# Attention values written to their block diagonal from PSUM, keys in fp32, output bias on GpSimd

### Which function is being tuned?

```python
x = x + tanh(g_xattn[0]) * attention0(layernorm(x), ctx, mask over queries)
x = x + tanh(g_ffn[0])   * moe(layernorm(x))          # 8 experts, top 2, and a shared one
x = x + tanh(g_xattn[1]) * block1(layernorm(x), ctx)  # attention, layernorm, GELU FFN, layernorm
x = x + tanh(g_ffn[1])   * ternary_ffn(layernorm(x))

# an attention:
Q, K, V = split_heads(q @ Wq + bq, k @ Wk + bk, v @ Wv + bv)
scores = where(masked, -inf, Q @ K.T / sqrt(16))
out = softmax(scores) @ V
return merge_heads(out) @ Wp + bp
```

### What was edited?

The context has 80 rows for a head where it had 78, split into a main part of 64 and a tail of 16. Two heads' main parts fill 128 partitions, and the tails of all eight heads fill another 128. ScalarE writes the main values from PSUM to their places, VectorE the tails (multiplied by a mask of heads); the transfers for values are gone. The context's tail columns are repeated in the input, so that the value product leaves the tail rows on the partitions that need them. The exponential is made in two instructions, main and tail. Keys are made by plain fp32 products of the raw weights in place of three fp32r products. The value bias, carried through the output weights, and the output bias are folded once for each stage, and GpSimd adds the result to x (first stage) or to the kept query (second stage). The order in the engines' bodies is changed around these. Cut to its core:

```diff
 CTX = 77
-CTXP = CTX + 1
+MAIN, TAIL = 64, 16
+CTXP = MAIN + TAIL
 ...
-    ctx = np.zeros((BATCH, P, KC, CTXP), np.float32)
+    ctx = np.zeros((BATCH, P, KC, P), np.float32)
     ctx[..., :CTX] = i["ctx_1024"].transpose(0, 2, 1).reshape(BATCH, KC, P, CTX).transpose(0, 2, 1, 3)
+    ctx[..., CTXP:] = np.tile(ctx[..., MAIN:CTXP], (P - CTXP) // TAIL)
     moe = []
     for w1, w3, w2 in [[i[f"L0_ffn_sw{n}"] for n in (1, 3, 2)]] + [[i[f"L0_ffn_w{n}"][e] for n in (1, 3, 2)] for e in range(EXPERTS)]:
 ...
-            def keys_values(b):
+            def keys(b):
                 dve.wait_ge(a.k_round, b.count + 1)
-                after(dve, a.v_spread[b.z], 16 * PIECES * (b.half + a.base // 2))
                 for m in range(KC):
-                    dve.scalar_tensor_tensor(a.k_parts[b.z][:, 1, m, :], a.misc[:, m * CTXP:(m + 1) * CTXP],
-                                             cols[:, a.bk + m:a.bk + m + 1],
-                                             a.k_parts[b.z][:, 0, m, :].bitcast(F32), ALU.add, ALU.subtract)
-                dve.tensor_tensor(a.v[b.z][:, :, 0:HD],
-                                  a.misc[0:CTXP, DIM:2 * DIM].rearrange("p (h n) -> p h n", n=HD),
-                                  a.bv[:].rearrange("p (h n) -> p h n", n=HD),
-                                  ALU.add).then_inc(a.kv_done, 1)
+                    last = dve.scalar_tensor_tensor(a.k_parts[b.z][:, 1, m, :], a.misc[:, m * CTXP:(m + 1) * CTXP],
+                                                    cols[:, a.bk + m:a.bk + m + 1],
+                                                    a.k_parts[b.z][:, 0, m, :].bitcast(F32), ALU.add, ALU.subtract)
+                last.then_inc(a.k_split, 1)
+
+            def value_tails(b):
+                after(dve, a.pv_ps, UNITS * (b.count - 1))
+                tails = a.misc[MAIN:P, DIM:2 * DIM].rearrange("p (m h n) -> p m h n", m=KC, n=HD)
+                for half in range(2):
+                    heads = slice(half * HPC // 2, (half + 1) * HPC // 2)
+                    last = dve.tensor_tensor(a.v_diagonal[b.z][half * MAIN:half * MAIN + MAIN, :, 1, heads, 0:HD], tails[:, :, heads, :],
+                                             headmask[MAIN:P, HPC // 2:].unsqueeze(1).unsqueeze(3).broadcast_to([MAIN, KC, HPC // 2, HD]),
+                                             ALU.mult)
+                last.then_inc(a.v_tail, 1)
 
 ...
                 u = UNITS * b.count + j
                 s, mx = scores_and_max(j)
                 dve.wait_ge(a.max_done, u + 1)
-                after(dve, a.pt_ps, u - 1)
-                dve.tensor_tensor(a.prob[j % 2].rearrange("p (c h) n -> p c h n", c=2), s,
+                after(dve, a.exp_done, u - 1)
+                dve.tensor_tensor(a.prob[j % 2][:].rearrange("p (c h) n -> p c h n", c=2), s,
                                   mx.unsqueeze(3).broadcast_to([P, 2, HPC // 2, CTXP]),
 ...
                 else:
                     kept = z_kept[:, bass.ds(BT * b.n, BT), :]
-                    dve.wait_ge(a.ln_kept, b.n + 1)
+                    dve.wait_ge(a.ln_kept, b.count + 1)
                     dve.tensor_tensor(kept, y, kept, ALU.add).then_inc(a.y_done, 1)
 
-            def clear_values(z):
 ...
+            def clear_diagonals():
+                dve.memset(a.v_diagonal[0][:], 0.0)
+                dve.memset(a.v_diagonal[1][:], 0.0).then_inc(a.cleared, 1)
+                for z in range(2):
+                    dve.memset(a.kd[z][:].bitcast(F32), 0.0).then_inc(a.cleared, 1)
+
+            def ones_of_values():
+
+                dve.wait_ge(a.cleared, 4 * a.stage + 1)
+                for z in range(2):
+                    for h in range(2):
+                        dve.memset(a.v_diagonal[z][h * MAIN:(h + 1) * MAIN, :, 0, h::2, HD:], 1.0)
+                    last = dve.tensor_copy(a.v_diagonal[z][:, :, 1, :, HD:],
+                                           headmask[:].unsqueeze(1).unsqueeze(3).broadcast_to([P, KC, HPC, VW - HD]))
+                last.then_inc(a.v_ones, 1)
+
+            def bias_of_output():
+
+                dve.wait_ge(a.bias_step, 4 * a.stage + 2)
+                dve.tensor_tensor(a.bias[:], a.bias_bank, a.bias[:], ALU.add).then_inc(a.bias_step, 1)
+                if a.stage == 0:
+                    dve.wait_ge(a.bias_step, 3)
+                    dve.tensor_scalar(a.bias[:], a.bias[:], gates[:, 0:1], None, ALU.mult).then_inc(a.bias_step, 1)
 
 ...
 
             def body(b, behind, ahead):
                 score_max(b, 0)
+                less_max(b, 0)
                 score_max(b, 1)
-                less_max(b, 0)
+                if behind:
+                    normalise(b.last(), 2)
                 less_max(b, 1)
                 if a.stage == 1 and not behind:
                     add_rows(second)
 ...
                     ln_aggregate(second)
                 if ahead:
                     ln_apply(b.next())
-                if behind:
-                    normalise(b.last(), 2)
-                if ahead:
-                    keys_values(b.next())
+                    keys(b.next())
+                    value_tails(b.next())
                 if behind:
                     normalise(b.last(), 3)
                 if ahead:
 ...
                 less_max(b, 2)
                 if behind:
                     o_residue(b.last())
+                if ahead > 1:
+                    ln_stats(b.next().next())
                 if ahead:
                     q_residue(b.next())
                 score_max(b, 3)
+                normalise(b, 1)
                 less_max(b, 3)
-                if ahead > 1:
-                    ln_stats(b.next().next())
-                normalise(b, 1)
+                if behind:
+                    residual(b.last())
                 if ahead > 1:
                     ln_aggregate(b.next().next())
-                if behind:
-                    residual(b.last())
 
             paired_blocks(dve, BATCH, body, a.base, 3)
 ...
+            def values(b):
+
+                act.wait_ge(a.k_split, b.count + 1)
+                after(act, a.pv_ps, UNITS * (b.count - 1))
+                if isinstance(b.n, int):
+                    act.wait_ge(a.v_ones, a.stage + 1)
+                main = a.misc[0:MAIN, DIM:2 * DIM].rearrange("p (m c h n) -> p m c h n", m=KC, h=2, n=HD)
+                for h in range(2):
+                    last = act.activation(a.v_diagonal[b.z][h * MAIN:(h + 1) * MAIN, :, 0, h::2, 0:HD], main[:, :, :, h, :], ACT.Copy)
+                last.then_inc(a.v_main, 1)
 ...
             def exponential(b, j):
                 act.wait_ge(a.scores_read, UNITS * b.count + j + 1)
-                act.activation(a.prob[j % 2], a.prob[j % 2], ACT.Exp,
+                after(act, a.pt_ps, UNITS * b.count + j - 1)
+                main, tail = a.pairs[j % 2][:, 0:PC - 1, :], a.pairs[j % 2][:, PC - 1, :]
+                act.activation(main.rearrange("p c (h n) -> p (c h) n", h=2), a.prob[j % 2][:, :, 0:MAIN], ACT.Exp, scale=HD ** -0.5)
+                act.activation(tail.rearrange("p (h n) -> p h n", n=TAIL), a.prob[j % 2][:, :, MAIN:], ACT.Exp,
                                scale=HD ** -0.5).then_inc(a.exp_done, 1)
 ...
             q_rounded(first)
-            if a.stage == 1:
-                query_kept(first)
 
             def body(b, behind, ahead):
                 if behind:
                     transposed(b.last(), 3)
                 exponential(b, 0)
+                if ahead:
+                    keys_rounded(b.next())
                 exponential(b, 1)
-                if ahead:
-                    keys_rounded(b.next())
                 transposed(b, 0)
+                if ahead:
+                    values(b.next())
                 mask_laid(b, 2)
                 if ahead:
                     x_rounded(b.next())
+                transposed(b, 1)
                 mask_laid(b, 3)
 ...
-            WQ, WK, WV, WP = range(4)
+            WQ, WV, WP = range(3)
+            RAW_K, RAW_P = 1, 3
 
             def keys_values(b):
                 pe.wait_ge(a.ctx_split, b.count + 1)
                 after(pe, a.y_done, b.count - 1)
                 for m in range(KC):
-                    product(pe, a.misc[:, m * CTXP:(m + 1) * CTXP],
-                            [(a.w_hi[:, WK, k, m * P:(m + 1) * P], a.w_lo[:, WK, k, m * P:(m + 1) * P],
-                              a.ctx_hi[b.z][:, k, :], a.ctx_lo[b.z][:, k, :]) for k in range(KC)])
-                product(pe, a.misc[0:CTXP, DIM:2 * DIM],
+                    for k in range(KC):
+                        pe.matmul(a.misc[:, m * CTXP:(m + 1) * CTXP], a.w_raw[:, RAW_K, k * DIM + m * P:k * DIM + (m + 1) * P],
+                                  a.ctx[b.z][:, k, 0:CTXP], start=k == 0, stop=k == KC - 1)
+                product(pe, a.misc[:, DIM:2 * DIM],
                         [(a.ctx_hi[b.z][:, k, :], a.ctx_lo[b.z][:, k, :], a.w_hi[:, WV, k, :], a.w_lo[:, WV, k, :])
```

(151 more changed lines are left out.)

81 lines of the change are left out of this document (41 added, 40 removed).

### What did one profiled run look like?

One profiled execution on the slowest core, in us unless ns is written; L12 is line 12 of the kernel. 1 busy time (PEld: TensorE's weight loads), 2 busy tenths in 40 slices (PEclk: granted clock), 3 DMA queues, 4 the chain that ended last, 5 costly groups with the idle time before them and its releaser, 6 DMA issues. The chain is left out here.

```text
span 1502.2 us, 27612 instructions
## 1 busy us (share of the span) xinstructions
PE 1283.4 (85%) x8876; PEld 1188.4 (79%) x8877; DVE 947.2 (63%) x2057; ACT 710.7 (47%) x1239; POOL 594.7 (40%) x696
## 2 busy tenths in 40 slices
PE   5899999969512999999965999999878999979998
PEld 5889899969412988888855999999867888868877
DVE  4666676758601543333345877777668878788886
ACT  3555555632100334444433666666434444546664
POOL 4122222217574001111125655553034545457776
PEclk9999999985755999999986999999889999989999
DMA  3222222232121022323223334332020000000001
GB/s 87 74 74 74 74 74 74 66 85 57 58 104 70 1 76 85 84 84 84 84 77 57 60 58 65 56 53 40 12 99 1 0 0 0 1 8 29 21 21 35
DMA packets 128538, 81.18 MB, mean 54 GB/s; under 512 B 70474, under 2 KB 120934, under 8 KB 128230
## 3 DMA queue, kind: packets, MB, share of 16 engines
q1 hardware_dynamic: 113968, 60.12, 15.5%
q0 software_dynamic: 11904, 16.82, 5.5%
q10 hardware_dynamic: 2614, 3.57, 0.8%
HBM read 40.94 MB, written 31.53 MB: 48 GB/s over the span
## 5 line engine op out<-in xcount | busy, mean ns | idle before, releaser
L706 PEld LDWEIGHTS PSUM<-s_a_v_diagonal,s_a_prob_t 128*128 128x128 f32 x1280 | 160.4, 195 | 35.5 <-DMA s_a_v_diagonal<-s_a_v 27.4
L706 PE MATMUL PSUM<-s_a_v_diagonal,s_a_prob_t 128*128 128x54 f32 (+2 forms) x1280 | 163.5, 277 | 28.5 <-DMA s_a_v_diagonal<-s_a_v 25.3
L1122 POOL TENSOR_TENSOR s_m_x_hi<-s_m_bias,s_ones 128x128 fp32r<-128x128 f32 x72 | 28.7, 399 | 261.2 <-PE PSUM L1495 185.5
L1640 POOL TENSOR_TENSOR s_f_h_lo<-s_f_h,s_f_h_hi 128x512 fp32r<-128x512 f32 x64 | 86.7, 1363 | 111.9 <-ACT s_f_h_hi L1607 111.8
L582 ACT ACTIVATE s_a_prob_t<-PSUM 128x640 f32<-128x640 f32 x128 | 89.9, 702 | 79.2 <-PE PSUM L692 77.8
L1360 DVE TENSOR_TENSOR s_m_h<-PSUM,s_m_h 128x256 f32<-128x256 f32 x72 | 30.6, 425 | 139.9 <-ACT s_m_h L1166 139.9
L408 DVE TENSOR_REDUCE s_a_row_max<-PSUM 128x8 f32<-128x624 f32 x128 | 102.7, 803 | 25.1 <-PE PSUM L637 21.4
L817 POOL DMA_INDIRECT s_x<-sorted_y,s_slots x60 | 94.2, 1570 | 48.6 <-DMA s_x<-sorted_y,s_slots 33.1
L566 ACT ACTIVATE s_a_prob<-s_a_prob 128x624 f32<-128x624 f32 x128 | 92.4, 724 | 23.6 <-DVE s_a_prob L415 19.3
L415 DVE TENSOR_TENSOR s_a_prob<-PSUM,s_a_row_max 128x624 f32<-128x624 f32 x128 | 100.0, 802 | 2.2
L692 PE MATMUL PSUM<-s_ident,s_a_prob 128*128 128x128 f32 x640 | 92.6, 276 | 2.0 <-ACT s_a_prob L566 2.0
(11 more groups left out here) (295 smaller groups left out, 4384.8 us busy)
## 6 DMA issues: line engine op xcount, KB each, us to landing
s_m_xn<-sorted_x SPq DMA_DIRECT2D x12, 771.0 KB, 5.5
sorted_y<-s_m_xn SPq DMA_DIRECT2D x11, 768.0 KB, 7.0
sorted_x<-s_zeros SPq DMA_DIRECT2D x16, 514.0 KB, 4.2
s_a_kd<-s_a_k_parts SPq DMA_DIRECT2D x256, 19.5 KB
s_x<-x SPq DMA_DIRECT2D x16, 256.0 KB, 3.6
s_moe_raw<-moe_w SPq DMA_DIRECT2D x16, 256.0 KB
y<-s_x SPq DMA_DIRECT2D x16, 256.0 KB, 2.1
s_late_raw<-moe_w SPq DMA_DIRECT2D x11, 256.0 KB, 2.7
```

The costliest lines, as they stand in the source:

```text
L706: last = pe.matmul(a.o_ps[:, first:first + heads, :], a.prob_t[j % 2][:, c, :], a.v_diagonal[b.z][:, j // BT, at:at + heads * VW].rearrang ...
L1640: pool.tensor_tensor(f.h_lo[m % 4][:], f.h[m % 4][:], f.h_hi[m % 4][:].bitcast(F32), ALU.subtract).then_inc(f.h_split, 1)
```

### How long did it take before?

| | before |
|---|---|
| median of 3 executions | 1501.33 us (1500.12 to 1501.49) |
| profiled execution | 1503.98 us, span 1502.2 us |
| TensorE matmul, busy | 1283.4 us (85%) |
| VectorE, busy | 947.2 us (63%) |
| ScalarE, busy | 710.7 us (47%) |
| GpSimd, busy | 594.7 us (40%) |
| chain that ended last: SyncE's queue (SPq) | 14% of the span |
| of that the issues of value transfers (L2294) | 9% of the span |
| the same chain: TensorE | 18% of the span |

### What was expected?

The prediction took SyncE's queue to bound the first attention stage and TensorE, 97% busy, the second. Savings of 42 and 11 us make 53 us, less some for a longer opening: 1450 us, range 1428 to 1475.

### Did it help?

New time over old: 0.9677, so faster.

The kernel after takes 1452.87 us (median; 1451.35 to 1454.11), the kernel before 1501.41 us beside it: a ratio of 0.9677, 95% interval 0.966 to 0.9694, or 48.5 us less. The profiled execution has a span of 1452.4 us, where it had 1502.2.

The account below looks back on a forecast made before the run.

Parts of the forecast that it names:

- The queue bounds the first stage: First attention stage: SyncE's queue bounds a block, issuing twelve value transfers in 10.37 us and eight key transfers in 5.19 us.
- The first stage falls from 19.2 to 16.6 us a block, 42 us: First attention stage, freed from SyncE's queue: a block falls from about 19.2 to about 16.6 us, 42 us over 16.
- The second stage falls from 16.9 to 16.2, 11 us: Second attention stage, TensorE 97% busy: a block goes from 16.9 to about 16.2 us, 11 us over 16 blocks.
- 0.6 us of waiting for values: Second stage: TensorE waited 10.7 us before the value products over about 14 blocks, some 0.6 us each.
- Six instructions fewer save 0.7 us a block: TensorE: six of 136 instructions go, four in the keys, two in the projection; at 0.121 us each, 0.7 us a block.
- New stalls of 0.5 us a block: Each block: ScalarE rounds keys ahead of the second exponential, TensorE's next transposes wait behind it, 0.5 us of new stalls.
- Some loss in a longer opening: Opening: it gets longer and takes some unsized part off the 53 us saved in the two stages.

### Why was the prediction right, and where its steps were off?

The forecast was 1450 us, and 1452.87 was measured. **The main cause is the time that twelve small value transfers took on SyncE's queue, 10.37 us of each block.** With those transfers alone left out of the kernel before, it took 1456.28 us; with twelve useless ones of the same shapes, into a tile that nothing reads, put into the kernel after, it took 1501.6, the time of before. The first says that nothing else is needed for 45.4 of the 48.5 us, the second that nothing else in the change makes up for them.

- *The queue bounds the first stage.* Right. With the useless transfers put in the queue issued for 17.3 of the 18.5 us of a block, and with the value transfers left out a block fell to 16.4 us; the DMA engines themselves were busy for 29% of the first stage in the kernel before. The Trainium skill, DMA: Bandwidth & Descriptors (section "Issuing engines are not separate DMA queues"), says that starting transfers from several engines only saves the time on the sequencer that initiates them, and that this is usually small beside the transfer. Here a value transfer took 0.86 us to issue, and the last of a block landed 1.2 us after its issue, so the issue was not small, and twelve of them were the larger part of a block; the measurement decides.
- *The first stage falls from 19.2 to 16.6 us a block, 42 us.* Right in kind; both ends were mis-sized. Counting instructions in two windows put the block at 19.2 us, but the second window, which ends at 330 us, held the end of the stage (its last TensorE work stands at 328.4). The 16.6 was not worked out from rows. By VectorE's key writing the blocks from number 3 on took 18.4 us before and 16.2 after; the 15 steps from the first block to the last gave 35.2 us, and the end of the stage, from the last keys to its last TensorE work, 3.9 more (38.9 to 35.0).
- *The second stage falls from 16.9 to 16.2, 11 us.* Right in size (16.84 to 16.18 us a block from number 2 on; 8.2 us over the 15 steps and 4.2 at the end of the stage, 39.1 to 34.9), but the account behind it was not. The prediction took TensorE as the bound there, with 0.6 us of waiting for values. The queue held that stage as well: in the kernel before, the value transfers of one block began at 906.44 us and those of the next at 923.21, 16.8 us on, with 16.1 us of issues between (SyncE's queue: start us, us, engine, line, operation, out<-in, count):

```profile
906.44 10.32 SPq L2294 DMA_DIRECT2D s_a_v_diagonal<-s_a_v  x12
916.98 0.36 SPq L2281 DMA_DIRECT2D s_a_ctx<-ctx  x1
917.54 0.33 SPq L2329 DMA_DIRECT2D s_ffn_raw<-ffn_w  x1
918.12 5.05 SPq L2288 DMA_DIRECT2D s_a_kd<-s_a_k_parts  x8
923.21 10.31 SPq L2294 DMA_DIRECT2D s_a_v_diagonal<-s_a_v  x12
```

Leaving the transfers out of the kernel before brought the block to 16.25 us with all 136 TensorE instructions.

- *Six instructions fewer save 0.7 us a block.* Right in size: six put into the kernel after cost 18 us, 0.65 us a block. Little of it was kept, as the next step shows.
- *New stalls of 0.5 us a block, because ScalarE rounds the keys ahead of the second exponential.* This step failed in its cause. A wait of 0.30 us a block is there, ahead of the second unit's transposes, and half of it goes with that order, but with ScalarE's second exponential back ahead of the key rounding the kernel took 1454.05 us, the same. What gave the six instructions back is spread over several of TensorE's groups. By the starts in its timeline, second stage, us a block, nine and ten blocks:

| group | kernel before, value transfers left out | kernel after |
|---|---|---|
| keys | 1.34 | 0.81 |
| projection | 1.74 | 1.47 |
| values | 0.75 | 0.90 |
| scores | 3.53 | 3.71 |
| probability transposes | 2.13 | 2.22 |
| wait before them | 0.00 | 0.30 |

The first two save 0.80, the other four cost 0.72. Of the values' 0.15, 0.11 is a second wait for ScalarE: from the last matmul of that group to the transposes behind it there are 0.23 us against 0.12, as their first weight load stands until the first exponential ends. From the timelines of TensorE's weight loads, the kernel after (start us, us, engine, line, operation, out<-in, count, idle time before and what ended it):

```profile
858.30 0.53 PEld L716 LDWEIGHTS PSUM<-s_ident,s_a_prob 128*128 128x128 f32 x5 [0.19 <-ACT s_a_prob L589]
```

and the kernel before with the value transfers left out:

```profile
862.32 0.59 PEld L691 LDWEIGHTS PSUM<-s_ident,s_a_prob 128*128 128x128 f32 x5
```

With six matmuls more in a block, four of them ahead of the keys, that wait is gone (0.12 us again). So the waits for ScalarE come to 0.30 + 0.11 = 0.41 us a block, near the 0.5 forecast, but the order that the prediction named accounts for 0.15 of them, and taking that away gave no time. Of the scores' 0.18, 0.12 is the wider context: a unit's six score matmuls have 320 columns in place of 312 and take 0.89 us in place of 0.86. The forecast's net gain of TensorE's side, 0.7 - 0.5 = 0.2 us, measured 0.2 us a block in the first stage (16.4 to 16.2) and under 0.1 in the second.


- *Some loss in a longer opening.* Right for the first stage (+3.1 us to the first keys). The second stage's opening gave 3.7 instead, which was not foreseen: from the experts' last VectorE instruction to the first keys it took 20.9 us (771.11 to 792.03) and takes 17.2 (736.85 to 754.08). The kernel after has one weight matrix less to split and fewer tiles to clear there; which of them gave it was not tried.

The sum came out in part because errors cancelled. By the traces the first stage's blocks and end gave 39.1 us where 42 were forecast, and the second's 12.4 where 11 were; the two openings together gave 0.6 where a loss of some 2 us was taken. The experts took 1.7 us more and the part behind the second stage 0.5 more, for which no cause was sought.

### What carries over to other kernels?

Add up the issue times of a queue over one round of a loop and compare the sum with the round: a queue that issues back to back can be the bound even where the DMA engines are 30% busy and TensorE is 97% busy, as in the second stage here, and a wait that is shown for one of its transfers is not the price of the queue. To price it, put in transfers of the same shape that no engine waits for. And price a wait on the busiest engine by taking it away: here half of one went, the groups behind it grew, and the time stayed.

### What was not expected of the hardware?

The issue time does not go by bytes. A value transfer took 10.37 / 12 = 0.86 us, a key transfer 5.19 / 8 = 0.65 us, though by the code a key transfer moves 19.5 KB in 64 pieces of 312 bytes and a value transfer about 7.5 KB on average in some 104 pieces of 72 bytes. The useless transfers of the same shapes took the same 0.86 us.

A switch from fp32 to fp32r matmuls shows in TensorE's starts, and costs time in some places only. TensorE's timeline of the kernel after, where the values' fp32r products follow the fp32 keys (columns as before):

```profile
238.81 1.02 PE L672 MATMUL PSUM<-s_a_ctx,s_a_w_raw 128*128 128x80 f32 x8
239.62 0.37 PE L657 MATMUL PSUM<-s_a_w_hi,s_a_ctx_hi 128*128 128x256 f32 x1
239.82 0.28 PE L658 MATMUL PSUM<-s_a_w_hi,s_a_ctx_lo 128*128 128x256 f32 x1
239.94 0.28 PE L659 MATMUL PSUM<-s_a_w_lo,s_a_ctx_hi 128*128 128x256 f32 x1
```

and the same place of the kernel before, where fp32r keys precede them:

```profile
233.90 0.28 PE L637 MATMUL PSUM<-s_a_ctx_lo,s_a_w_hi 128*128 128x78 f32 x1
234.01 0.32 PE L635 MATMUL PSUM<-s_a_w_hi,s_a_ctx_hi 128*78 128x256 f32 x1
234.17 0.28 PE L636 MATMUL PSUM<-s_a_w_hi,s_a_ctx_lo 128*78 128x256 f32 x1
```

The next matmul starts 0.20 us after the first of the group behind fp32, 0.16 us behind fp32r, and 0.12 us inside a group. That alone is no loss here: the first starts 0.07 us after the last key behind fp32 and 0.11 behind fp32r, so that from the last key to the second value matmul it is 0.27 us in both kernels. In the scores there is a loss: six matmuls that follow the fp32 value products take 0.97 us, and 0.89 us where they follow the projection. The kernel after has one such place more in a block, the second unit's scores, and of the 0.18 us that the scores lost the wider context leaves 0.06 for it. A cause for it was not sought.
